# The down product of a fused MLP layer by seven sub-products for eight, over a half of the operand that slides through SBUF

### What is the reference?

```python
xn = _layernorm(x)                                # x: 8192 tokens x 4096, f32
# branch 1: gated MLP with a top-k mask, I = 11008
s = silu(xn @ w_gate.T)
s = s with the I/2 smallest |s| of each token set to 0
a = (s * (xn @ w_up.T)) @ w_down.T
# branch 2: base product and 8 experts of rank 16
base = xn @ W_base.T + b_base
w = normalised max(softmax(xn @ W_gate.T) - thr, 0)      # per token and expert
moe = einsum(xn @ A_w, w, B_w) * 2.0
y = x + a + base + moe
```

### What does the change do?

Down now also forms each pair of output tiles by seven products. The masked operand doesn't fit in SBUF with its three sums, so the 43 pairs of inner tiles go through 22 slots (`PT` raw or differences, `ET` sums), used as a ring. Pass v of 32 works on output pair v mod 16 over a window of 22 pairs (v < 16) or the other 21 (v >= 16); from one pass to the next at most two slots get a new pair, which is loaded, masked if need be (`mask_late`) and turned into sums (`fill`). Passes 0 and 1 stay plain and run together over the first 22 pairs. Every pass loads its z from DRAM, adds its products in `evict_down`, and stores it, so z is read and written twice; x is added in the second round. The pairs that were masked while up ran are now all kept in DRAM too (`p_scr`, 19 for 10), since the ring throws them out. The weight sums of down are made as in the other stages.

```diff
 
 
-STEPS = [("t", 0), ("t", 1), ("m", 0, 0, 2), ("t", 2), ("m", 0, 2, 3), ("m", 1, 0, 3), ("t", 3),
-         ("m", 0, 3, 4), ("m", 1, 3, 4), ("m", 2, 0, 4), ("m", 3, 0, 4), ("t", 4), ("m", 4, 0, 4),
-         ("t", 5), ("m", 5, 0, 4), ("t", 6), ("m", 6, 0, 4), ("m", 7, 0, 4), ("t", 7),
-         ("m", 8, 0, 4)]
+STEPS = [("t", 0), ("t", 1), ("m", 0, 0, 2), ("t", 2), ("m", 1, 0, 2), ("m", 0, 2, 3),
+         ("m", 1, 2, 3), ("t", 3), ("m", 2, 0, 3), ("m", 0, 3, 4), ("m", 1, 3, 4),
+         ("m", 2, 3, 4), ("m", 3, 0, 4), ("t", 4), ("m", 4, 0, 4), ("t", 5), ("m", 5, 0, 4),
+         ("t", 6), ("m", 6, 0, 4), ("m", 7, 0, 4), ("t", 7), ("m", 8, 0, 4)]
...
 
-X_AT = {0: (0, 1), 2: (2,), 4: (3,), 7: (4,), 10: (5,), 12: (6,), 15: (7,)}
+X_AT = {0: (0, 1, 2), 2: (3,), 4: (4,), 7: (5,), 9: (6,), 12: (7,)}
+XB = (0, 1, 2, 0, 1, 0, 1, 0)
+XPREV = (None, None, None, 0, 1, 3, 4, 5)
+XUSE = tuple(XB[:t + 1].count(XB[t]) for t in range(NM))
 
 
...
-NRAWS = 3
+NRAWS = 4
+NTSM = 3
...
+NSLOT = 22
+DPOS = list(range(P_OWN, NP)) + list(range(P_OWN))
+NKEEP = NRES + NRM
+NDJ = NP - NKEEP
+A0 = (0, 0, 1, 3, 4, 5, 7, 8, 10, 11, 12, 14, 15, 16, 18, 19)
+NV = 2 * NQ
+VA = [a for a in A0] + [a + NSLOT for a in A0]
+VW = [NSLOT] * NQ + [NP - NSLOT] * NQ
+VSUBS = {22: (4, 4, 3, 3, 4, 4), 21: (4, 3, 3, 3, 4, 4)}
+FILLS = {1: list(range(NSLOT))}
+for _v in range(2, NV):
+    FILLS[_v] = list(range(VA[_v - 1] + VW[_v - 1], VA[_v] + VW[_v]))
+    assert len(FILLS[_v]) <= 2
...
+NPC = NSLOT // 2
+DCH0 = {0: NCH, 1: NCH}
+DCH = [(0, 2 * _c, 2) for _c in range(NPC)]
+for _v in range(2, NV):
+    DCH0[_v] = NCH + len(DCH)
+    _w = VA[_v]
+    for _n in VSUBS[VW[_v]]:
+        DCH.append((_v, _w, _n))
+        _w += _n
+DCH0[NV] = NCH + len(DCH)
+NALL = NCH + len(DCH)
+D2 = DCH0[2]
...
+for _v, _w, _n in DCH:
+    DOFF.append(DOFF[-1] + 128 * (2048 if _v < 2 else 4 * _n * 128))
...
-    nc = bass.Bass("TRN2", target_bir_lowering=False)
+    nc = bass.Bass("TRN2", target_bir_lowering=False, dynamic_dma_scratch_size=8192)
...
+    PT, ET = [], []
+    for w in range(NSLOT):
+        PT.append(at(f"pt{w}", RES0 + 4096 * w if w < NRES else 4096 * (w - NRES), 2048, F16))
+    for w in range(NSLOT):
+        e = 4096 * (NSLOT - NRES) + 3072 * w if w < 20 else R0 + 9216 + 3072 * (w - 20)
+        ET.append(at(f"et{w}", e, 1536, F16))
+    assert 4096 * (NSLOT - NRES) + 3072 * 20 <= FX
...
+    def operand(w, p):
+
+        P, E = PT[w % NSLOT], ET[w % NSLOT]
+        return {2: P[:, 0:512], 3: P[:, 512:1024], 4: P[:, 1024:1536], 5: P[:, 1536:2048],
+                1: E[:, 0:512], 6: E[:, 512:1024], 7: E[:, 1024:1536]}[p]
...
+            sync.wait_ge(pM, 7 * NG)
+            for w in range(NRES, NRES + 4):
+                sync.dma_start(out=PT[w][:, :], in_=p_h[w, :, :]).then_inc(dPL[w - NRES], 16)
+            sync.wait_ge(vPR, NJU)
+            ld_u(NKEEP)
+            ld_s(NKEEP)
+            sync.dma_start(out=p_h[NRES - 1, :, :], in_=PT[NRES - 1][:, :]).then_inc(dPO, 16)
+            for w in range(NRES + 4, NKEEP - 2):
+                sync.dma_start(out=PT[w][:, :], in_=p_h[w, :, :]).then_inc(dPL[w - NRES], 16)
+            ld_u(NKEEP + 1)
+            ld_s(NKEEP + 1)
+            for w in range(NKEEP - 2, NKEEP):
+                sync.dma_start(out=PT[w][:, :], in_=p_h[w, :, :]).then_inc(dPL[w - NRES], 16)
+            ld_u(NKEEP + 2)
+            ld_s(NKEEP + 2)
...
+            st_z(0)
+            ld_z(2)
+            for v in range(2, NV):
+                if v + 1 < NV:
+                    sync.wait_ge(pCH, DCH0[v] + 1)
+                    for w in FILLS[v + 1]:
+                        ld_u(w)
+                if v < NQ and len(FILLS[v]) > 1:
+                    ld_s(FILLS[v][1])
+                st_z(v - 1)
+                if v == NQ:
+                    sync.wait_ge(vPR, NJU + NDJ)
+                    ld_x(v)
+                if v + 1 < NV:
+                    ld_z(v + 1)
+                    if FILLS[v + 1] and FILLS[v + 1][0] < NP:
+                        ld_s(FILLS[v + 1][0])
+                    if v + 1 == NQ:
+                        ld_s(FILLS[NQ][1])
+                if NQ <= v < NV - 1:
+                    sync.wait_ge(vXA, 2 * (v - NQ) + 2)
+                    ld_x(v + 1)
...
+                    if t == 0:
+                        for q in range(4):
+                            gpsimd.dma_start(out=xb[0][:, q * 1024:(q + 1) * 1024],
+                                             in_=x_h[0:128, q * 1024:(q + 1) * 1024]
+                                             ).then_inc(dXQ[q], 16)
+                        continue
...
-            for n in range(NDI):
-                o, w, k, nk = DIT[n]
-                if n < 3:
-                    gpsimd.wait_ge(pCH, NCH - 2 + n)
-                elif n == 3:
-                    gpsimd.wait_ge(pCH, NCH)
+            for n in range(NCH, NALL):
+                if n - NRAWS < NCH:
+                    gpsimd.wait_ge(pRW, n - NRAWS + 1)
+                elif n - NRAWS < D2:
+                    gpsimd.wait_ge(pCH, n - NRAWS + 1)
                 else:
-                    gpsimd.wait_ge(pDW, n - NDS + 1)
-                c = w * nk * 128
+                    gpsimd.wait_ge(pRW, n - NRAWS + 1 - NPC)
+                o0, o1 = DOFF[n - NCH], DOFF[n - NCH + 1]
                 gpsimd.dma_start(
-                    out=DWS[n % NDS][:, 0:c],
-                    in_=wd_h[DOFF[n]:DOFF[n + 1]].rearrange("(p n) -> p n", p=128)
-                ).then_inc(dDW[n % NDS], 16)
+                    out=raw[n % NRAWS][:, 0:(o1 - o0) // 128],
+                    in_=wd_h[o0:o1].rearrange("(p n) -> p n", p=128)
+                ).then_inc(dW[n % NRAWS], 16)
...
-                                parts = {5: ((0, 1),), 2: ((1, 0),), 7: ((0, 0), (0, 1)),
-                                         6: ((1, 0), (1, 1))}[p]
-                                for i, (r, th) in enumerate(parts):
-                                    ins = mm(bank[:, :], bwb[g % 2][:, r * 128:(r + 1) * 128],
-                                             hwT[:, th * 512:(th + 1) * 512], False,
-                                             i == len(parts) - 1)
+                                r, hw = {5: (0, hwT[:, 512:1024]), 2: (1, hwT[:, 0:512]),
+                                         7: (0, hwS[:, :]), 6: (1, hwS[:, :])}[p]
+                                ins = mm(bank[:, :], bwb[g % 2][:, r * 128:(r + 1) * 128],
+                                         hw, False, True)
...
+            for n in range(NCH, D2):
+                w0 = DCH[n - NCH][1]
+                tensor.wait_ge(dW[n % NRAWS], 16 * (n // NRAWS + 1))
+                for oo in range(4):
+                    for hf in range(2):
+                        if n == NCH:
+                            tensor.wait_ge(vEV, NB + 2 * oo + hf - 8 + 1)
+                    for kk in range(4):
+                        w, r = w0 + kk // 2, kk % 2
+                        if oo == 0 and r == 0:
+                            if w < NRES:
+                                tensor.wait_ge(vPR, JIDX[DPOS[w]] + 1)
+                            elif w < NKEEP:
+                                tensor.wait_ge(dPL[w - NRES], 16)
+                            else:
+                                tensor.wait_ge(vPR, NJU + w - NKEEP + 1)
+                        last = n == D2 - 1 and kk == 3
+                        c = (4 * oo + kk) * 128
                         for hf in range(2):
-                            q = 2 * oo + hf
-                            if q < 8:
-                                tensor.wait_ge(vEV, NB + q - 8 + 1)
-                            else:
-                                tensor.wait_ge(vYE, q - 8 + 1)
+                            o = (2 * r + hf) * 512
+                            ins = mm(ps[(NB + 2 * oo + hf) % 8][:, :],
+                                     raw[n % NRAWS][:, c:c + 128], PT[w][:, o:o + 512],
+                                     n == NCH and kk == 0, last)
+                            if last:
+                                ins.then_inc(pM, 1)
+                release(pCH)
+            for n in range(D2, NALL):
+                v, w0, nk = DCH[n - NCH]
+                first, final = n == DCH0[v], n == DCH0[v + 1] - 1
+                tensor.wait_ge(vT, n + 1 - NPC)
+                tensor.wait_ge(vFL, w0 + nk - 1)
+                for j, p in enumerate(PRODS):
+                    q = dbank0(v) + j
+                    bank = ps[q % 8]
+                    if j == 2:
+                        release(pRW)
+                    if first:
+                        tensor.wait_ge(vEV, q - 8 + 1)
                     for kk in range(nk):
-                        k = k0 + kk
-                        it = DTILES[k]
-                        pr, r = it % NP, it // NP
-                        if oo == 0 and r == 0:
-                            if pr in JIDX and not pr < NRM:
-                                tensor.wait_ge(vPR, JIDX[pr] + 1)
```

(256 more changed lines are left out.)

235 lines of the change are left out of this document (97 added, 138 removed).

### Where does the old version spend its time?

One profiled execution on the slowest core, in us unless ns is written; L12 is line 12 of the kernel. 1 busy time (PEld: TensorE's weight loads), 2 busy tenths in 40 slices (PEclk: granted clock), 3 DMA queues, 4 the chain that ended last, 5 costly groups with the idle time before them and its releaser, 6 DMA issues.

```text
span 3853.2 us, 47876 instructions; the slowest of 8 cores (3827.0 to 3853.2 us)
## 1 busy us (share of the span) xinstructions
PE 3750.2 (97%) x17720; PEld 1714.3 (44%) x17720; DVE 2053.1 (53%) x3075; ACT 1219.3 (32%) x836; POOL 371.1 (10%) x694
## 2 busy tenths in 40 slices
PE   5998999999999999999999999999899999999999
PEld 3453444444444444444444444444344444444444
DVE  5456777777765888868887555886610000000000
ACT  3210111111114999999999970001300000000000
POOL 1000100000001111111111111000000000000000
PEclk9999999999999999999999999999999999999999
DMA  9547877776778666776666666778986655565564
GB/s 231 98 71 127 161 136 131 131 131 131 132 132 181 129 141 130 151 138 138 109 139 134 112 109 128 174 170 220 261 184 125 120 117 123 109 126 118 117 126 86
DMA packets 185158, 532.52 MB, mean 138 GB/s; under 512 B 20704, under 2 KB 66272, under 8 KB 181728
## 3 DMA queue, kind: packets, MB, share of 16 engines
q0 software_dynamic: 99360, 357.72, 54.8%
q1 hardware_dynamic: 85568, 171.74, 13.1%
HBM read 733.97 MB, written 101.71 MB: 217 GB/s over the span
## 4 chain that ended last, share of the span: by engine, by line
PE 83%; DMA 7%; DVE 7%; issue 2%; SPq 1%; DVEq 0%; ACT 0%; POOLq 0%; ACTq 0%
PE q L624 83%; DMA ph<-u_scr 2%; DMA xb<-x 2%; DMA raw<-wuF 1%; DMA raw<-wbF 1%; DVE junkD L1170 1%; DVE tsm L1089 1%; DVE tsm L1087 1%; DVE lns L936 1%; DVE tsm L1085 0%; DVE ph L1231 0%; DMA sl<-s_scr 0%; DVE tb L973 0%; SPq L398 0%; DMA sb<-s_scr 0%
## 5 line engine op out<-in xcount | busy, mean ns | idle before, releaser
L624 PE MATMUL q<-xv,tsm 128*128 128x512 f16 x7760 | 1748.1, 379 | 1.7 <-DVEq L1158 0.8
L624 PE MATMUL q<-ph,raw 128*128 128x512 f16 x5504 | 1194.4, 380 | 18.5 <-DVE ph L1231 16.6
L624 PEld LDWEIGHTS q<-xv,tsm 128*128 128x128 f16 x7760 | 759.2, 98 | 920.6 <-issue 8.3
L886 ACT ACTIVATE junkA<-selA,mid 128x5504 int8<-128x5504 f16 x192 | 937.4, 4882 | 86.8 <-DMA selA<-a_scr 69.6
L624 PEld LDWEIGHTS q<-ph,raw 128*128 128x128 f16 x5504 | 539.0, 98 | 673.7 <-issue 29.5
L624 PE MATMUL q<-xv,raw 128*128 128x512 f16 x3104 | 737.9, 381 | 33.8 <-DVEq L1092 33.3
L1355 DVE TENSOR_TENSOR zb<-q,zb 128x512 f32<-128x512 f32 x64 | 41.3, 686 | 929.7 <-PE q L624 929.2
L624 PEld LDWEIGHTS q<-xv,raw 128*128 128x128 f16 x3104 | 302.2, 98 | 409.6 <-issue 53.7
L1085 DVE TENSOR_TENSOR tsm<-raw 128x512 f16<-128x512 f16 x388 | 165.1, 425 | 542.0 <-PE q L624 434.9
L875 ACT ACTIVATE sst<-cof 128x512 f16<-128x512 f32 x152 | 93.4, 630 | 849.1 <-DVE cof L1126 849.1
L1087 DVE TENSOR_TENSOR tsm<-raw 128x1024 f16<-128x1024 f16 x388 | 265.6, 685 | 0.0
(11 more groups left out here) (107 smaller groups left out, 1417.7 us busy)
## 6 DMA issues: line engine op xcount, KB each, us to landing
raw<-wuF POOLq DMA_DIRECT2D x172, 512.0 KB, 6.8
raw<-wsF POOLq DMA_DIRECT2D x152, 512.0 KB, 6.5
raw<-wdF POOLq DMA_DIRECT2D x112, 448.0 KB, 5.0
raw<-wbF POOLq DMA_DIRECT2D x64, 512.0 KB, 6.8
raw<-wdF POOLq DMA_DIRECT2D x56, 480.0 KB, 4.9
a_scr<-tb SPq DMA_DIRECT2D x40, 512.0 KB, 12.9
s_scr<-sst SPq DMA_DIRECT2D x38, 512.0 KB, 7.6
u_scr<-uo POOLq DMA_DIRECT2D x34, 512.0 KB, 8.0
```

The costliest lines, as they stand in the source:

```text
L624: ins = tensor.matmul(out, lhsT, rhs, start=start, stop=stop)
L886: ins = scalar.activation(out=junkA[:, :], in_=selA[:, p * HALF:(p + 1) * HALF], func=AT.Sign, bias=mid[:, t:t + 1], scale=-1.0, accum_out ...
```

### What were the times without the change?

| | |
|---|---|
| time, median of 3 | 3868.07 us (3862.19 to 3870.57) |
| span of the profiled core | 3853.2 us (cores: 3827.0 to 3853.2) |
| busy PE / DVE / ACT / POOL | 3750.2 / 2053.1 / 1219.3 / 371.1 us |
| matmuls | 17,720 |
| mean granted TensorE clock | 0.995 of full |
| DMA | 532.52 MB at a mean of 138 GB/s |

### What was predicted before the run?

TensorE's matmul count was taken to bound down. Savings of 138.9, 7, 8 and 12 us made 166 us together; after waits, net gain about 146 us, so 3722 us, between 3690 and 3775.

### Faster or slower?

The kernel now needs 4.6% less time.

The kernel after takes 3687.17 us (median of 5, 3682.23 to 3688.98) against 3868.07 us (median of 5, 3851.87 to 3871.54): ratio 0.9542, 95% interval 0.9521 to 0.9564, 181 us less. Ratios here leave out executions in which a die ran at a clearly lower granted clock. The kernel before was timed anew beside the first four experiments, and took 3868.2 to 3898.1 us there, so their ratios are not set against 0.9542; the experiments are read from the stages of their profiled executions. In the profiled execution after, cores 4 and 5 had a granted clock of 0.87 and 0.85 in the first 240 us (core 1: 0.96) and came out of them 16 to 20 us late, so core 1 is read, before and after.

The account below looks back on a forecast made before the run.

Parts of the forecast that it names:

- fewer matmuls in down: Down, where TensorE is the limit: 4860 matmuls for 5504, 644 fewer at 0.2156 us each, 138.9 us less.
- The new traffic and the new work of VectorE: Down, strongest way to the other side: loads and masks late by 5 us or more in 30 passes, near 3880 us.
- The waits of the passes with two masked pairs: Down, six passes loading both s tiles through one buffer: 2 to 4 us of waiting in each, some 18 us.
- The start of down: Start of down: it keeps some of its 16.6 us of waits for masks.
- the experts' matmuls: Experts: 2 x 16 matmuls dropped, 7 us less.
- the moved turning: Transposes moved behind the first sums, counted under the head: shorten a gap with longest single wait 10.8 us; 8 us gained.
- x in parts and a third x buffer: Head: cuts into 37.6 us of waits for the normalised x; 12 us gained.
- VectorE at 28 us of work on average in each pass of 33.2 us: Down: VectorE's sums, additions, fills and masks take 28 us a pass, 31 with two masked pairs, of TensorE's 33.2.
- 209 GB/s in down: Down: DMA moves about 222 MB in 1,060 us, near 209 GB/s, near a limit but under it.

Follow-up runs that it names:

- the first four experiments: Kernel after with plain down (ratio 0.9803), two sum buffers (0.9486), three raw slots (spans 3669.1 to 3734.9 us), or late first-gate-tile load (0.9443), each alone.

### Why was the prediction right in the main, and where its terms were off?

Forecast was 146 us less; measured were 181. The time, 3687.17 us, lies 3 us below the lower end of the forecast range of 3690 to 3775. What the change does was forecast rightly. That the sum comes out 35 us short is the balance of three terms: down gained 21 us more than forecast, the stages ahead of it 25 us more, and the head 9.5 us less.

**The main cause: fewer matmuls in down.** The forecast counted 4860 matmuls for 5504 at 0.2156 us, 138.9 us. The trace after has just these 4860, and down became shorter by 139.8 us, from 1217.2 to 1077.4. With down put back to eight products and all else kept new, it took 1216.4 us, so the 139 us belong to the new down and not to what runs ahead of it. The new traffic and the new work of VectorE made a matmul no dearer: the stage took 0.2211 us for each before, 0.2217 after. TensorE's busy share says nothing of this: 97% before and 98% after. The Trainium skill, "Trainium Kernel Development and Optimization", section Performance Expectations, calls the busy time of matmuls a bad measure of how close a kernel is to its roofline, since matmuls are pipelined. This case agrees that it is a bad measure, though for another reason: the share counts matmuls that can be spared, and hardly moved while 139 us of them left. The share of weight loads moved as little, from 44 to 45%.

**The waits of the passes with two masked pairs: about the right size, another pattern.** Two masked pairs share one buffer for their s tiles in six passes, and the forecast was 2 to 4 us of waiting in each, some 18 us. On core 1 there were 5.9, 0.6, 1.0, 0.5, 1.4 and 8.9 us, 18.3 in all; that is the most of any core, and the others have 9.5 to 18.0. On every core the first and the last hold most of it. In the last, SyncE issued the load of the s tile behind two loads of z, and VectorE stood for it; its timeline, with ScalarE's, on core 1 of the kernel after:

```profile
3139.30 1.91 ACT L1010 ACTIVATE ad<-sd 128x2048 f16<-128x2048 f16 x1 [29.73 <-DMA sd<-s_scr]
3141.32 1.23 DVE L1335 TENSOR_TENSOR ad<-ad,thb 128x2048 f16<-128x2048 f16 x1 [14.09 <-ACT ad L1010]
```

By then TensorE had used up the sums that lay ready, and it stood for 7.65 us:

```profile
3147.56 3.39 PE L696 MATMUL q<-pt,raw 128*128 128x512 f16 x8 [7.65 <-DVEq L1203]
```

**The start of down: mis-sized.** The forecast let it keep part of its 16.6 us of waits for masks. Before, 24 pairs had to be loaded and masked within the first four output tiles; now three, and the other 21 are spread over fifteen passes. In the 77 us of the new start TensorE was busy for 76.64. The 18.5 us of waits that the plain down had there on core 1 (16.6 for masks, 1.9 for a load) are about what the masked passes cost later, so the two cancel and the count of matmuls is left nearly bare. The forecast gave only the second half of this trade, some 18 us too little gain.

**Gate, base and up: the step that failed.** The forecast took 7 us for the experts' matmuls and 8 for the moved turning of their weighted values. Measured are 40.1 us, and the two terms themselves held about: with few buffers as before and the load of the stored gate tiles as late as before, base, which has the experts' matmuls, was 7.5 us shorter by medians of cores that spread over 5 to 8 us, and the gap behind the turning gave back 7.1 us. (The forecast took the longest wait, 10.8 us, for the turning's; it was the one behind the late load of a stored gate tile.) What it passed over is the fourth raw slot and the third sum buffer, although the 33.3 us that TensorE waited for the weight sums were in the lines it quoted. With three raw slots again, these stages took 15.0 us longer; with two sum buffers 7.1; with both 21.4. Some of it is not in the idle column at all: after a gap of 6.34 us the next eight matmuls took 3.57 us where 1.89 is usual, so a long wait cost more than its length. The load of the stored gate tiles, now issued earlier, is covered by the same buffers: issued late again, it cost nothing with the new buffers and 5.5 us in gate (1.9 to 8.8) with the small ones. Some 5 us of the gain in gate were not traced to one change.

**The head: over-sized.** The forecast gave 12 us to x in parts and a third x buffer; the first seven-product matmul came 2.5 us earlier by the median of the profiled execution, in which two cores had a granted clock of 0.87 and 0.85, and 4.6 to 6.0 us earlier in the later runs with the same head (216.8 to 218.2 for 222.8). The waits for normalised x fell from 37.6 to 28.4 us on core 1, but three x loads now go ahead of the gate weights, and 13.3 us of waits for these weights are new. The wait was moved more than removed.

**VectorE and DMA.** The forecast had VectorE at 28 us of work on average in each pass of 33.2 us; its own terms add up to nearer 27, and core 1 had 23.5 us a pass where there are masks and some 21 where there are none. For DMA it had 209 GB/s in down, close to a limit but under it; core 1 moved 199 GB/s at a share of 0.86 to 0.87 in the passes. The weights landed 9.6 us after issue (512 KB) instead of 5.0 (448 KB). The Trainium skill, "Trainium Kernel Development and Optimization", section Key Constraints, says that transfers issued from different engines run on the same 16 DMA engines and interleave. This trace agrees: the weights come from GpSimd's queue, which moved 357.72 MB before and after, and what was added is issued by SyncE (219.98 MB in place of 171.74 on its queue), and still the weights landed later. With three weight slots, VectorE waited 285.5 us for down's weights instead of 138.7 (core 1), and down took 57 to 67 us more on four cores of that execution, but only 1 to 10 us more on the other four, and no core lost so much in another execution of the same kernel. So the fourth slot is no side matter: it guards down's gain against loads that land late. With four slots no core took over 3687.4 us in the five timed executions; with three, cores 0, 1, 6 and 7 took 3732.0 to 3734.9 us in the profiled one.

### What carries over to other kernels?

When TensorE sets the time, count matmuls stage by stage, and then ask of every new transfer what slack stands between its landing and TensorE; here one more weight slot was worth 15 us in the old stages, and in the new one 57 to 67 us on the cores whose loads landed late and 1 to 10 us on the others. Waits scattered over a stage are a term of the sum like any other: if the change adds a buffer where they arise, price them, with the slow matmuls that can follow. A stage that all cores run in the same time (here gate, 942.5 us on all eight) shows an effect that the noise of the stages behind it hides. A burst of masking that must be done before a stage can be spread over its passes if the operand slides, but loading ahead through a single buffer leaves its longest waits where two such pairs fall in one pass.

### What did the runs show of the hardware?

The start of down moved 229 GB/s at a DMA share of 0.93 and still left TensorE busy for 99.5% of it.

A gap can cost more than its idle time. After 6.34 or 10.85 us without a matmul the next eight took 3.57 us, after 7.65 us 3.39 us, after gaps under 1 us the usual 1.89. The granted clock, read over those eight matmuls, shows it (core 1 before: the 11 us up to the end of the 10.85 us gap, then the eight matmuls, then the 9 us behind them; start and end, us, busy of PE, PEld, DVE, ACT, POOL, then PEclk, DMA share, GB/s):

```profile
346.00:357.40 11.40, 0.57 (x3) 0.09 (x2) 4.00 (x5) 0.00 (x0) 0.00 (x0) 0.75 0.35 64
357.40:361.00 3.60, 3.59 (x9) 1.30 (x10) 2.32 (x4) 0.00 (x0) 0.00 (x0) 0.50 0.02 5
361.00:370.00 9.00, 9.00 (x41) 3.96 (x40) 7.34 (x12) 2.49 (x4) 1.06 (x2) 0.95 0.50 66
```

0.50 is the lower of the clock's two levels, 1.2 GHz for 2.4. The engine stood idle before it fell and was back at work before it rose. The length of the gap alone doesn't decide: before, on core 6, a gap of 2.09 us was followed by eight matmuls in 3.57 us, and on core 2 one of 2.92 us by eight in 1.89.
